# Attention and expert layer: weights in quadrant rows, first x tiles transposed on TensorE, attention in halves, and another order of the last projections

### What is the reference?

```python
def attn(x, Wq, bq, Wk, bk, Wv, bv, Wproj, bproj, wq_feat, wk_feat):
    q, k, v = x @ Wq + bq, x @ Wk + bk, x @ Wv + bv        # 16 heads of 64
    q_prime = exp(einsum('bnhd,df->bnhf', q, wq_feat))     # 256 features
    k_prime = exp(einsum('bnhd,df->bnhf', k, wk_feat))
    D_inv = 1 / (einsum('bnhf,bhf->bnh', q_prime, k_prime.sum(axis=1)) + 1e-06)
    context = einsum('bnhf,bnhd->bhfd', k_prime, v)
    out = einsum('bnhf,bhfd,bnh->bnhd', q_prime, context, D_inv)
    return out @ Wproj + bproj

def ffn(x, Wr, br, W1, b1, W2, b2):
    top1 = argmax(x.mean(axis=1) @ Wr + br)                # one expert per sequence
    return relu(x @ W1[top1] + b1[top1]) @ W2[top1] + b2[top1]

x = x + attn(layernorm(x))
x = x + ffn(layernorm(x))
```

### What was edited?

Weights: the host lays out wq, wk and wv by quadrants, each quadrant as 128 rows of 2048 numbers, and in SBUF a quadrant is contiguous too. Start: an identity matrix is loaded; the first four normalized x tiles are transposed by matmuls with it into the PSUM banks of the features and copied out by ScalarE and VectorE, half each; x tiles 2 and 3 are transposed inside slot 1. The other tiles go by DMA as before. The loads after x tile 1 are issued after the first tile is normalized. VectorE's order of weight sums changes, and TensorE waits for the s2 and the s4 block apart. Query slots: an attention of two feature blocks is issued as two of one. Tail: the output projection of tile 28 is spread over slots 64 and 65, beside the exps; those of 29, 30 and 31 follow in slots 66 to 68. The last two attention tiles are transposed into new buffers. SyncE's order of y loads, attention transposes and stores changes. The share of the last two tiles in the mean of y is computed by TensorE from the residual stream in float32, with the reciprocal deviation as the moving operand, where before the last tile's normalized values were used.

```diff
...
@@ -104,9 +105,9 @@
         raw = bvw(off, 128, 8192).rearrange("p (dc c) -> p dc c", c=D)
         s2, s3, s4 = [bvw(off + 16384 + 4096 * i, 128, 2048)
                       .rearrange("p (dc c) -> p dc c", c=512) for i in range(3)]
-        return {"raw": raw, "11": raw[:, 0:4, 0:512], "12": raw[:, 4:8, 0:512],
-                "21": raw[:, 0:4, 512:1024], "22": raw[:, 4:8, 512:1024],
-                "s2": s2, "s3": s3, "s4": s4}
+        b11, b12, b21, b22 = [bvw(off + 4096 * i, 128, 2048)
+                              .rearrange("p (dc c) -> p dc c", c=512) for i in range(4)]
+        return {"raw": raw, "11": b11, "12": b12, "21": b21, "22": b22, "s2": s2, "s3": s3, "s4": s4}
 
     WA, WB = wparts(0), wparts(28672)
 
@@ -127,6 +128,8 @@
     attk = [bvw(102400 + 4096 * i, 128, 2048) for i in range(2)]
     attT = [bvw(110592 + 4096 * i, 128, 2048).rearrange("p (c t) -> p c t", t=256)
             for i in range(2)]
+    attT += [bvw(16384 + 4096 * i, 128, 2048).rearrange("p (c t) -> p c t", t=256)
+             for i in range(2)]
     qk = [bvw(119040 + 2048 * i, 128, 1024) for i in range(4)]
     snap = [[fv(127232 + 6144 * i + 2048 * j, 128, 512) for j in range(3)] for i in range(2)]
...
@@ -288,18 +295,16 @@
     PLAN_L = [[(0, 1)], [(0, 2)], [], [], [(0, 6)], [(0, 5)], [], [],
               [(0, 7)], [], [], [], [(0, 4)], [(0, 3)], [], []]
 
-    FEAT_Q, ATT_Q = (0, 5, 8, 13), (1, 5, 10, 13)
+    FEAT_Q, ATT_Q = (0, 5, 8, 13), ((1, 0), (3, 0), (5, 1), (5, 1), (10, 2), (10, 2), (13, 3), (13, 3))
     PLAN_P = {8: (0, 0, 4), 9: (0, 4, 8), 10: (1, 0, 4), 11: (1, 4, 8),
               12: (2, 0, 4), 13: (2, 4, 8), 14: (3, 0, 4), 15: (3, 4, 8)}
-    FEAT_E, ATT_E = (0, 4, 8, 12), (1, 5, 9, 13)
+    FEAT_E, ATT_E = (0, 4, 8, 12), tuple((k, k // 4) for k in (1, 1, 5, 5, 9, 9, 13, 13))
+    PLAN_S = [{0: (r, 0, 4), 4: (r, 4, 8), 8: (r + 1, 0, 4), 12: (r + 1, 4, 8)} for r in (0, 2)]
     PLAN_E = {0: (0, 0, 4), 1: (0, 4, 8), 4: (1, 0, 4), 5: (1, 4, 8),
               8: (2, 0, 4), 9: (2, 4, 8), 12: (3, 0, 4), 13: (3, 4, 8)}
     T_END = 2 * NG + NH + 4
 
 
-
-    LDY = {0: ((0, 0), (0, 1)), 1: ((0, 2),), 2: ((0, 3), (1, 0)), 3: ((1, 1), (1, 2)),
-           4: ((1, 3),)}
 
     U1 = [(k, j) for j in range(11) for k in (0, 1)]
     U1 += [(k, j) for k in (0, 1) for j in range(11, 16)]
@@ -320,6 +325,12 @@
 
     def evictions(T, k):
         return EVICT_A[k] if T < 2 * NG else plan(T, k)
+
+    def att_buf(u):
+        return attT[u % 2 + (2 if u >= NH - 2 else 0)]
+
+    def out_tile(T):
+        return T - 36 if T < 2 * NG + NH else max(T - 37, NH - 4)
 
     def unit_kind(T):
...
@@ -349,17 +360,14 @@
 
         ldxA(0)
         ldxA(1)
+        sp.wait_ge(s_ap[0], 2)
         sp.dma_start(out=bkc[:], in_=bk_d.rearrange("(c p) -> p c", p=128),
                      allow_slow_non_contiguous=True).then_inc(s_bk, 16)
-        tpx(0)
-        tpx(1)
         ldxA(2)
         ldxA(3)
-        tpx(2)
+        xq_store(0)
         ldxA(4)
-        tpx(3)
         ldxA(5)
-        xq_store(0)
         for T in range(2 * NG):
             g = T // 2
             if T % 2 == 0 and T >= 2 and g + 1 < NG:
@@ -397,9 +405,9 @@
 
         def tpa(u):
             sp.wait_ge(s_qt, 4 * (u + 1))
-            if u >= 2:
+            if 2 <= u < NH - 2:
                 sp.wait_ge(s_pj, 4 * (u - 1))
-            sp.dma_start_transpose(out=attT[u % 2].rearrange("p c (t k) -> p (c t) k", k=128),
+            sp.dma_start_transpose(out=att_buf(u).rearrange("p c (t k) -> p (c t) k", k=128),
                                    in_=attk[u % 2]).then_inc(s_ta[u % 2], 16)
 
         def x1_store(u):
@@ -421,27 +429,41 @@
             ).then_inc(s_ldy[k % 2], 16)
 
         ldxq(0)
-        for T in range(2 * NG, T_END + 1):
+        for T in range(2 * NG, 2 * NG + NH):
             if T % 2 == 0 and (T - 30) // 2 < NG:
                 ldxq((T - 30) // 2)
-            if 0 <= T - 35 < NH:
+            if 0 <= T - 35:
                 tpa(T - 35)
-            if 0 <= T - 34 < NH:
+            if 0 <= T - 34:
                 ldxB(T - 34)
             if T == 2 * NG + 4:
                 sp.wait_ge(s_ctxf, 8)
                 sp.dma_start(out=wrc, in_=wrc_d[:, :]).then_inc(s_wr, 16)
-            if 0 <= T - 37 < NH:
-                y_store(T - 37)
-            if T == 2 * NG + NH:
-
+            if T == 2 * NG + NH - 1:
                 sp.wait_ge(s_c[0][3], 2 * NG + NH)
                 for b in range(2):
                     sp.wait_ge(s_yst[b], 16 * 4)
-            for k, r in LDY.get(T - 2 * NG - NH, ()):
-                ldy(k, r)
-            if 0 <= T - 36 < NH:
+                ldy(0, 0)
+            if 0 <= T - 37:
+                y_store(T - 37)
+            if T == 2 * NG + NH - 1:
+                ldy(0, 1)
+            if 0 <= T - 36:
                 x1_store(T - 36)
+        tpa(NH - 3)
+        ldxB(NH - 2)
+        for k, r in ((0, 2), (0, 3), (1, 0)):
+            ldy(k, r)
+        tpa(NH - 2)
+        ldy(1, 1)
+        ldy(1, 2)
+        ldxB(NH - 1)
+        tpa(NH - 1)
+        y_store(NH - 5)
+        ldy(1, 3)
+        for u in range(NH - 4, NH):
+            x1_store(u)
+            y_store(u)
 
         for b in range(2):
...
@@ -587,20 +609,31 @@
                 if L == 1 and t == 0:
                     act.wait_ge(s_ldxA[1], 16)
                 apply(L, xA[L], t)
+
+        def evict_x(u):
+            for i in (0, 2):
+                act.wait_ge(s_tp, 4 * u + i + 1)
+                act.activation(XT[u // 2]["raw"][:, u % 2, 2 * i:2 * i + 2, :],
+                               PF[i // 2][:, 0:512].rearrange("p (dc t) -> p dc t", t=256),
+                               AF.Copy).then_inc(s_xeA, 1)
+
+        evict_x(0)
+        evict_x(1)
         def norm_y(L, q):
             if q == 0 and L >= NH + 2:
                 act.wait_ge(s_yst[L % 2], 16 * ((L - NH) // 2))
-                act.wait_ge(s_ysum, 2 * (L - NH - 1))
+                act.wait_ge(s_ysum, 2 * min(L - NH - 1, NH - 2))
...
@@ -611,46 +644,41 @@
                     snap_ab(T, b, n)
                 if 4 <= T < NH - 4 and k == 9:
                     ln_rstd(T + 4)
-        for T in range(2 * NG + 4, T_END + 1):
+        for T in range(2 * NG + 4, 2 * NG + NH):
             f = 8 * (T - 2)
-            feats, unit = T < 2 * NG + 2 + NH, T < 2 * NG + NH
             L = NH + T - 37
             norm = L >= NH
-            if unit:
-                exp(f)
...
-                if feats:
-                    exp(f)
-                    exp(f + 1)
+            exp(f)
+            snap_ab(T, 0, 1)
+            exp(f + 1)
+            snap_ab(T, 0, 6)
+            snap_ab(T, 0, 7)
+            exp(f + 2)
+            exp(f + 3)
+            if norm:
                 ln_rstd(L)
-                if feats:
-                    exp(f + 2)
-                    exp(f + 3)
-                norm_y(L, 0)
-                if feats:
-                    exp(f + 4)
-                    exp(f + 5)
-                norm_y(L, 1)
-                if feats:
-                    exp(f + 6)
-                    exp(f + 7)
-                norm_y(L, 2)
-                norm_y(L, 3)
+            exp(f + 4)
+            exp(f + 5)
+            if norm:
+                for q in range(4):
+                    norm_y(L, q)
+            exp(f + 6)
+            exp(f + 7)
+        for T in range(2 * NG + NH, 2 * NG + NH + 2):
+            for i in range(8):
+                exp(8 * (T - 2) + i)
+                if T == 2 * NG + NH and i == 3:
+                    ln_rstd(2 * NH - 5)
+        for L in range(2 * NH - 5, 2 * NH - 2):
+            if L > 2 * NH - 5:
+                ln_rstd(L)
+            for q in range(4):
+                norm_y(L, q)
+        ln_rstd(2 * NH - 2)
+        ln_rstd(2 * NH - 1)
+        for L in range(2 * NH - 2, 2 * NH):
+            for q in range(4):
+                norm_y(L, q)
 
         for b in range(2):
...
+        IN_K = dict(zip(("11", "21", "22", "12"), s_wk))
+        IN_V = dict(zip(("11", "12", "21", "22"), s_wv))
+        IN_Q = {q: s_wq for q in ("11", "12", "21", "22")}
+
+        def evict_x(u):
+            for i in (1, 3):
+                dve.wait_ge(s_tp, 4 * u + i + 1)
+                dve.tensor_copy(XT[u // 2]["raw"][:, u % 2, 2 * i:2 * i + 2, :],
+                                PF[i // 2][:, 512:1024].rearrange("p (dc t) -> p dc t", t=256)
+                                ).then_inc(s_xeD, 1)
 
         def xcombine(g, step):
             X = XT[g % 2]
             if step == 0:
-                for b in range(2):
-                    dve.wait_ge(s_tx[b], 16 * (g + 1))
+                if g < 2:
+                    dve.wait_ge(s_xeA, 4 * (g + 1))
+                    dve.wait_ge(s_xeD, 4 * (g + 1))
+                else:
+                    for b in range(2):
+                        dve.wait_ge(s_tx[b], 16 * (g - 1))
                 i_c = dve.tensor_tensor(X["t3"], X["22"], X["12"], ALU.subtract)
...
```

(253 more changed lines are left out.)

60 lines of the change are left out of this document (15 added, 45 removed).

### Where does the old version spend its time?

One profiled execution on the slowest core, in us unless ns is written; L12 is line 12 of the kernel. 1 busy time (PEld: TensorE's weight loads), 2 busy tenths in 40 slices (PEclk: granted clock), 3 DMA queues, 4 the chain that ended last, 5 costly groups with the idle time before them and its releaser, 6 DMA issues.

```text
span 2764.8 us, 55444 instructions; the slowest of 8 cores (2756.3 to 2764.8 us)
## 1 busy us (share of the span) xinstructions
PE 2652.3 (96%) x18597; PEld 1431.7 (52%) x18850; DVE 1552.1 (56%) x3099; ACT 1145.7 (41%) x1605; POOL 551.7 (20%) x306
## 2 busy tenths in 40 slices
PE   3999999989999999879999999999999999999999
PEld 2666666666666666434444444444444444444444
DVE  5766666566777777755555545555643333333343
ACT  2677777776767667634444444444300000000000
POOL 2111111013454455521000000000022222211221
PEclk9999999999999999989999999999999999999999
DMA  9656565467887887886454244355955555555553
GB/s 200 190 156 153 155 155 154 109 133 205 226 226 224 230 230 217 211 180 144 122 137 115 92 115 122 98 128 128 228 166 163 171 177 183 183 175 172 160 170 131
DMA packets 349650, 458.51 MB, mean 166 GB/s; under 512 B 210352, under 2 KB 282304, under 8 KB 337088
## 3 DMA queue, kind: packets, MB, share of 16 engines
q1 hardware_dynamic: 327568, 395.41, 50.8%
q0 software_dynamic: 12592, 25.97, 6.5%
q10 hardware_dynamic: 9216, 33.56, 3.0%
HBM read 249.64 MB, written 180.36 MB: 156 GB/s over the span
## 4 chain that ended last, share of the span: by engine, by line
PE 93%; issue 2%; DVE 2%; DMA 2%; SPq 1%; ACT 1%; DVEq 0%; ACTq 0%; POOL 0%; POOLq 0%
PE pc L1411 12%; PE pc L1492 12%; PE pa L1492 10%; PE pc L1430 8%; PE pc L1537 6%; PE pf L1547 6%; PE pa L1537 6%; PE pf L1492 6%; PE pc L1547 6%; PE pc L1403 5%; PE pa L1547 4%; PE pf L1268 2%; PE pf L1314 2%; PE pa L1335 2%; PE pa L1292 2%; PE pa L1411 2%
## 5 line engine op out<-in xcount | busy, mean ns | idle before, releaser
L557 ACT ACTIVATE arena<-pf 128x1024 bf16<-128x1024 f32 x512 | 503.3, 1022 | 171.2 <-PE pf L1314 97.3
L1411 PE MATMUL pc<-arena 128*128 128x256 bf16 x3072 | 379.7, 274 | 36.9 <-DMA arena<-arena 33.2
L1492 PE MATMUL pc<-arena 128*128 128x512 bf16 x1507 | 381.4, 380 | 11.4 <-DMA arena<-w,idxh 9.7
L1411 PEld LDWEIGHTS pc<-arena 128*128 128x128 bf16 x3072 | 283.1, 98 | 97.8 <-issue 67.2
L1492 PE MATMUL pa<-arena 128*128 128x512 bf16 x1252 | 315.6, 380 | 2.7 <-ACT arena L685 1.0
L1710 POOL TENSOR_TENSOR arena<-arena,ctxT 128x1024 f32<-128x1024 f32 x64 | 150.2, 2368 | 602.6 <-DMA arena<-x1scr 592.4
L1492 PEld LDWEIGHTS pc<-arena 128*128 128x128 bf16 x1536 | 150.2, 98 | 192.1 <-issue 11.8
L1430 PE MATMUL pc<-arena 128*128 128x512 bf16 x962 | 232.6, 384 | 15.9 <-DMA arena<-arena 5.9
L1104 DVE SCALAR_TENSOR_TENSOR arena<-pf,arena 128x512 bf16<-128x512 f32 x192 | 132.7, 691 | 161.7 <-ACT arena L685 81.0
L1492 PEld LDWEIGHTS pa<-arena 128*128 128x128 bf16 x1280 | 125.3, 98 | 153.3 <-issue 3.3
L1492 PE MATMUL pf<-arena 128*128 128x512 bf16 x753 | 195.0, 379 | 0.8
(11 more groups left out here) (127 smaller groups left out, 3396.6 us busy)
## 6 DMA issues: line engine op xcount, KB each, us to landing
arena<-x SPq DMA_DIRECT2D x64, 1024.0 KB, 6.8
hscr<-arena SPq DMA_DIRECT2D x128, 512.0 KB, 3.3
arena<-hscr SPq DMA_DIRECT2D x64, 1024.0 KB, 7.9
x1scr<-arena SPq DMA_DIRECT2D x32, 1024.0 KB, 5.2
out<-arena ACTq DMA_DIRECT2D x64, 512.0 KB, 7.8
arena<-x1scr SPq DMA_DIRECT2D x31, 1024.0 KB, 12.4
xqscr<-arena SPq DMA_DIRECT2D x16, 1792.0 KB, 8.6
arena<-xqscr SPq DMA_DIRECT2D x16, 1792.0 KB, 11.6
```

The lines of the kernel that those rows point to most:

```text
L557: act.activation(qk[f % 4], PF[f % 2][:, :], AF.Exp).then_inc(s_exp, 1)
L1411: i_m = pe.matmul(bank[:, jj * 256:(jj + 1) * 256], wt[:, dc, c:c + 128], xt[:, dc, :], start=(first and dc == 0 and jj == 0), stop=(dc == ...
L1492: i_m = pe.matmul(bank, wt[:, dc, :], mv[:, dc, :], start=(first and dc == 0), stop=(dc == 3), skip_group_check=True)
```

### What were the times without the change?

| | before |
|---|---|
| time, median of 3 runs | 2766.45 us (2765.17 to 2869.32) |
| the profiled execution's own time | 2766.39 us |
| its span on the slowest core (core 4) | 2764.8 us |
| spans of the 8 cores | 2756.3 to 2764.8 us |
| TensorE busy | 2652.3 us (96%) |
| VectorE busy | 1552.1 us (56%) |
| ScalarE busy | 1145.7 us (41%) |
| GpSimd busy | 551.7 us (20%) |
| chain that ended last | TensorE 93%, issue 2%, VectorE 2%, DMA 2% |
| TensorE busy, 0 to 25 us | 0.00 us |
| TensorE busy, 25 to 50 us | 14.60 us |
| TensorE busy, 50 to 75 us | 18.49 us |
| TensorE busy, 1000 to 1100 us (query slots) | 98.29 us |
| TensorE busy, 1150 to 1210 us (tail and router), in steps of 10 us | 7.53, 8.47, 4.14, 7.68, 1.27, 4.91 us |
| mean DMA share, 0 to 50 us | 1.02 and 1.07 in its halves |

### Did it help?

Change in run time: +0.83%.

| | before | after |
|---|---|---|
| median time | 2766.45 us | 2789.74 us |
| ratio to before, 95% interval | | 1.0083 (1.007 to 1.0096) |
| span of the profiled slowest core | 2764.8 us (core 4) | 2786.2 us (core 1) |
| TensorE busy | 2652.3 us (96%) | 2692.9 us (97%) |
| mean granted TensorE clock, by core | 0.993 to 0.995 | 0.991 to 0.993 |

What follows compares the result with a forecast made beforehand. The prediction took TensorE to bound the kernel except at the two seams. Start -10 us, query slots -3 us and tail -2 us summed to -15 us: 2751 us, with a range of 2735 to 2766 us.

Steps and rivals of the forecast that it cites:

- The serial chain to the gather: End of the tail: the chain of 6.61 us to the gather stays, with no gain or loss counted.
- Halved attentions: Query slots: issuing attentions in halves gives back part of TensorE's idle time, -3 us.
- TensorE's idle 8 us: Query slots: TensorE idle 1.7 us in 100 us, some 8 us over 32 slots.
- The start: Kernel start, up to and including the first value unit: -10 us in all.
- The term of 8 us for the first matmul: Start: matmul transposes replace part of a 14.2 us DMA transpose wait, so TensorE's first matmul gains 8 us.
- The 2 us for less crowded DMA: Start: less crowded DMA and an earlier wait in the first value unit gain 2 us.
- The cost of the two inline transposes: Start: to be taken off the gain for two transposes issued inline; no size given.
- The tail: Last slots: less projection work behind the exps, against a last transpose behind seven y loads, not three: -2 us.
- The rival: Tail: seven y transposes, 4 to 5 us each, delay the last projection 15 us or more; 2772 us, no own chance.

### Why was the prediction wrong?

It said 2751 us, a gain of 15 us; the kernel took 2789.74 us, a loss of 23 us. The main cause of the measured outcome is two small pieces of the change. One is the float32 reduction of the last two tiles between the last statistics and the router: with bfloat16 values in its place alone the kernel went from 1.0083 to 1.0035 times the time before, and the way from the last deviation of y to the mean, 12.1 to 18.4 us by core, fell to 6.4. The other is the attention half that was moved two steps later in every query slot: with the pair whole again alone it went to 1.0043, and the stretch of the query slots fell by 12 us. With both undone it took 1.0006 times, interval 0.9995 to 1.0017.

- **The serial chain to the gather was taken to stay as it is.** This step failed, and it cost most. The prediction priced the tail's end at nothing, though the diff replaces 16 bfloat16 matmuls by 32 float32 ones and four with ones. In before, 3.9 us lay between the last deviation of y and the mean; in after it was 18.4 us on the slowest core, of which 15.4 us are these matmuls and their weight loads at a granted clock of 0.50. Some 7 of the 15.4 us are that clock, as an estimate from the 16 float32 records of the other reduction, which took 1.84 us at 1.00 and 3.54 us at 0.50. What they spared, the wait for the scaling, is 5 us for two tiles. VectorE and GpSimd stood idle meanwhile.
- **Halved attentions were to give back a part of TensorE's idle 8 us, -3 us.** The sign was wrong, and the idle time was mostly not there: of the 1.7 us in 100 that looked idle before, 1.0 us is listed as waits, all of 0.2 us and for nothing that the profile shows, and some matmul records are missing in that trace. The step asked how much idle time could go, and not which engine takes the result of an attention, and when. The quotient of a pair needs both halves. With the second half two steps later, VectorE began the quotient 2.7 us behind the first attention matmul in place of 1.1 us, and the next attention, which needs the PSUM tile that the quotient reads, waited about 0.4 us in nearly every slot. The way from the first query exp to the first exp of slot 64, where the tail begins, took 538.7 us (median of the cores) in place of 528.6. Moving VectorE's statistics back had no effect (2788.7 us), so it was not that. The Trainium skill (TensorE: Matmul & The Clock Gate, Architectural detail) says that ScalarE and VectorE are strict first in, first out; the trace agrees as far as it goes: VectorE stood for 1.54 us before the quotient and took up nothing behind it, though whether that was ready is not shown. With the pair whole it took 526.5 us, 2 us less than before, so a small gain was to be had there.
- **The start was to gain 10 us.** The term of 8 us for the first matmul was nearly right: it came 6.8 us sooner. What failed is the step from there to the end of the start. The head start was gone by 60 us: in slot 1 VectorE had the statistics of x tile 3 and the copies of two transposed tiles besides the V sums. That this work is the bound is argued; no run took it away. The first key exp came 1.4 us later on the slowest core, which is within the spread of the cores. The 2 us for less crowded DMA did not come at all: the last Wk quadrant was waited for 20.8 us with long rows and 20.6 us without, and Wv 12 us sooner left the time where it was (1.0077, interval 1.0053 to 1.0102). Putting the V sums first on VectorE moved the wait to its other results and also gave nothing (1.0086). The cost of the two inline transposes was named in the sum and not taken off.
- **The tail was to gain 2 us, from filled gaps against a later transpose.** Both sides of this mechanism were there, and the size was somewhat small: between the first exp of slot 64 and the last deviation the new order won 4.1 us between the slowest cores and 3.1 between the medians. The transposes did hold SyncE's queue. It issued three y transposes, one of attention and two more of y with no gap between them, and only then the last load of x, 2.0 us after ScalarE had set its buffer free at 1171.6 us. The load ended at 1183.5 us; through GpSimd's additions and sums, which end at 1197.2 us, it stands in the chain right in front of the float32 products.
- **The rival, 2772 us since late transposes hold the last projection by 15 us or more,** had the right side. Its mechanism was there in part, but not at its price: the last projection started 38.2 us behind the first exp of slot 64, where it started 42.0 us behind it before, so it lost nothing by itself. Its time was too low by 18 us.
- **Open:** why the query slots also got 3 us shorter with the bfloat16 mean alone, and how the loss before the mean divides between the float32 form and GpSimd's late sums, which stood in front of it: with the sums left late and bfloat16 values they cost nothing that shows, and float32 with earlier sums was not run. Open is also the halt of TensorE for 2 us in the key slots, with the lower clock behind it, which took some 4 us from two cores of the kernel with both pieces undone.

### What carries over to other kernels?

Where a matmul with one moving column replaces a wait on the critical chain, price it by its weight loads, in the type it has and at the clock it will find: here 32 such products in float32 cost 13.7 us, and the wait that they saved 5 us. Look also at what stands in front of it: products that could have run early were held behind another engine's late sums. Before a piece of TensorE's work is split or moved within a saturated loop, ask which engine takes its result and when; here the later half made the engine behind it late, and its lateness came back to TensorE in nearly every slot. A head start at a kernel's beginning is worth only what the next bound stage lets through, so follow it to the first mark that both traces have in the steady state before counting it. And read a difference of a few microseconds between two slowest cores beside the spread of all eight.

### What did the hardware show that was not expected?

A float32 matmul with 128 x 128 stationary values and one moving column appeared as two weight loads and two matmuls in the records, 213 ns apart (32 records in 6.83 us), so 427 ns for each product of the program at a granted clock of 0.50. Sixteen such records at 1.00 took 1.84 us, 115 ns apart, with weight loads of 192 ns in place of 333. TensorE's product and weight-load columns were both full (10.00 of 10.00 us) through 1200 to 1210 us, and the granted clock stayed at 0.50 there and in the window behind it. On core 2 the same products began behind a short gap (0.69 us) at 1.00. The clock was 0.96 in 1194 to 1196 us and 0.50 from 1196 us on, with both columns full from 1192 us. Transposing by a bfloat16 matmul with an identity was cheap: sixteen blocks of 128 x 128 took 1.05 us in slot 1 and 1.87 us as the first work of the kernel.
